# Scores of a query tile issued in one go: four row groups in four PSUM banks, and new instruction orders, in an attention and mixture-of-experts kernel

## The diff under test

The scores of all 16 heads of a query tile are issued together: four bias matmuls and then four 32-row matmuls, one row group to each of banks 0 to 3. The second half of a tile's banks waits for the subtraction of the second half of the tile before. The attention loops go by tiles instead of halves on PE, ACT and DVE. The product of values for both halves is issued at the end of a tile's turn, after a dummy matmul. The transpose of the attention output and its projection move from bank 7 to the second half of the bank of value products (`PV_BANK`, bank 6); products of values wait for the residual that reads it. The transpose of the normalised rows and the logits stay in bank 7, one tile later. Routing of the first set moves from the start of step 10 to the end of the turn of tile 5, its ranks to the turn of tile 6. The dummies before the transposes of normalised rows go; one comes before each pair of value products, and two sets at the end. In the tail, the shared expert's down products go by `f` and come ahead of experts 0 and 1 and of the first group's transposes.

```diff
@@ -72,7 +68,8 @@
 XSLOTS = 20
 UPBANKS = 3
-ROUTED = QLAG + 2 * SETS[0][1]
+ROUTED = SETS[0][1] + 2
+RANKED = ROUTED + 1
 def xattn_moe(nc, x, ctx_t, mask, small, wo_r, bo, w_all, out):
...
@@ -299,9 +296,14 @@
             n = SETS[b][1] - SETS[b][0] + 1
             return ps[:, MISC_BANK, 64:64 + n * NE].rearrange("p (t e) -> p t e", e=NE)
-        def chain_bank(q):
-
-            return 3 if q == NT - 2 else MISC_BANK
+        def out_ps(q):
+            return ps[:, 3, 0:P] if q == NT - 2 else ps[:, PV_BANK, 256:256 + P]
+        def norm_ps(q):
+            return ps[:, 3, 0:P] if q == NT - 2 else ps[:, MISC_BANK, 0:P]
         def shared_ps(b, t):
...
@@ -485,7 +487,7 @@
             add_bias(1)
             tables()
             split = SETS[0][1]
+            for q in range(split + 1):
                 root_inverse2(q)
...
@@ -597,31 +598,41 @@
             def copy_rows(q):
                 norm(q, 1, copy_done)
+            def read_v(i):
+                c = 4 * i
+                n = min(4, B * CH - c)
+                act.wait_ge(vt_done, i + 1)
+                act.activation(v_ones[:, c:c + n, :, 0:VH],
+                               ps[:, MISC_BANK, 0:n * P].rearrange("p (c i v) -> p c i v", i=2, v=VH), ACT.Copy)\
+                    .then_inc(vblk_ready, 1)
+            for q in range(NT):
+                if q == 1:
+                    read_v(1)
+                if q == 2:
+                    act.wait_ge(xt_done, NT)
+                    act.activation(xn_t[:, 1, :], ps[:, MISC_BANK, :], ACT.Copy).then_inc(xn_read, 1)
+                if q >= 3:
+                    read_xn2(q - 3)
+                if q >= 2:
+                    read_attn(q - 2)
+                if q == RANKED:
                     gap_exps(0)
+                if q >= 1:
+                    read_transposed(2 * q - 2)
+                exps(2 * q)
+                if q == 0:
+                    read_v(0)
+                if q >= 1:
+                    read_transposed(2 * q - 1)
+                if q == 1:
+                    read_v(2)
+                if q >= 3:
+                    copy_rows(q - 3)
+                if 2 <= q < NT - 1:
+                    norm(q - 2, 0, xn2_done)
+                exps(2 * q + 1)
             def relu(u):
                 act.wait_ge(up_done, u + 1)
...
@@ -645,20 +656,24 @@
                 act.activation(y_sb[:, i % YSLOTS, :], ps[:, Y_BANK[i % 2], 0:D], ACT.Copy,
                                scale=xg[:, i, WT:WT + 1]).then_inc(y_read, 1)
+            read_transposed(NU - 2)
+            norm(NT - 3, 0, xn2_done)
+            read_attn(NT - 2)
+            read_xn2(NT - 3)
             read_transposed(NU - 1)
             relu(0)
+            copy_rows(NT - 3)
             read_attn(NT - 1)
             norm(NT - 2, 0, xn2_done)
             relu(1)
             read_xn2(NT - 2)
             relu(2)
             norm(NT - 1, 0, xn2_done)
             relu(3)
             read_xn2(NT - 1)
+            copy_rows(NT - 2)
             copy_rows(NT - 1)
+            read_group(0)
             for i in range(NTILE):
                 relu(block_of(i))
                 if i == 1:
...
@@ -856,31 +873,36 @@
                 with nc.allow_low_precision("whole numbers below eight"):
                     dve.tensor_reduce(tile_net[:, b, 0:n], tile_cmp[:, 0:n, :], AX_X, ALU.add).then_inc(net_done, 1)
+            for q in range(NT):
+                scores_max(2 * q)
+                if q == RANKED:
                     read_ranks(0)
                     count_extra(0)
+                scores_sub(2 * q)
+                if q >= 2:
+                    residual(q - 2)
+                if 2 <= q < NT - 1:
+                    residual_stats(q - 2)
+                scores_max(2 * q + 1)
+                scores_sub(2 * q + 1)
+                if q == NT - 1:
+                    residual_stats(q - 2)
+                if q == 0:
                     dve.wait_ge(x_in[1], 16)
                     layer_norm_stats(0, x_sb, 1)
+                if q == 1:
                     layer_norm_apply(1, 0, x_sb, xn, 1)
+                if q >= 3:
+                    top_of(q - 3)
+                if q == ROUTED:
+                    route(0)
+                if q >= 1:
+                    attention_out(q - 1)
+                if q == RANKED:
                     weigh(0)
+                if q == RANKED + 1:
                     nets(0)
             def square(u):
                 dve.wait_ge(relu_done, u + 1)
                 if u >= HSLOTS:
...
@@ -896,18 +918,19 @@
                 dve.tensor_tensor(x2[:, first:last, :], bank[:, first % TB:first % TB + last - first, :],
                                   x2[:, first:last, :], ALU.add).then_inc(base_done, 1)
+            residual(NT - 2)
+            residual_stats(NT - 2)
+            attention_out(NT - 1)
             top_of(NT - 3)
             square(0)
             residual(NT - 1)
+            residual_stats(NT - 1)
+            square(1)
             top_of(NT - 2)
             square(2)
             top_of(NT - 1)
             route(1)
+            square(3)
             def add_terms(b, first, last, base):
...
@@ -1002,30 +1025,32 @@
             keep_warm(1)
             pe.wait_ge(ident_ready, 2)
-            def scores(k):
-                b, qt, half = k // UPB, k % UPB // 2, k % 2
-                if k < UPB:
+            def scores(q):
+                b, qt = q // TB, q % TB
+                if b == 0:
                     pe.wait_ge(xn_read, qt + 1)
-                    pe.wait_ge(bias_ready, 1 if k < 2 else 2)
-                if k == 0:
+                    pe.wait_ge(bias_ready, 1 if q == 0 else 2)
+                if q == 0:
                     pe.wait_ge(kblk_ready, 1)
-                if k == 1:
                     pe.wait_ge(v_read, 1)
-                if k == UPB:
+                if q == TB:
                     pe.wait_ge(kblk_ready, 2)
                     pe.wait_ge(bias_ready, 3)
                     pe.wait_ge(xn_read, TB + 1)
-                at_least(pe, sub_done, k - 1)
-                for i in range(2):
-                    pe.matmul(heads_of(2 * (k % 2) + i), lhsT=ident_bf[:, :],
-                              rhs=mask_bias[:, b * TB + qt, :].unsqueeze(1).broadcast_to([P, JH, SK]),
-                              start=True, stop=False)
-                q = slice(qt * P, (qt + 1) * P)
-                for i in range(2):
-                    dims = slice((2 * half + i) * RG, (2 * half + i + 1) * RG)
-                    last = pe.matmul(heads_of(2 * (k % 2) + i), lhsT=xn_t[dims, b, q], rhs=kblk[dims, b, :, :],
-                                     start=False, stop=True)
-                last.then_inc(score_done, 1)
+                for half in range(2):
+                    at_least(pe, sub_done, 2 * q - 1 + half)
+                    for i in range(2):
+                        pe.matmul(heads_of(2 * half + i), lhsT=ident_bf[:, :],
+                                  rhs=mask_bias[:, q, :].unsqueeze(1).broadcast_to([P, JH, SK]),
+                                  start=True, stop=False)
+                at = slice(qt * P, (qt + 1) * P)
+                for g in range(2 * H // UH):
+                    dims = slice(g * RG, (g + 1) * RG)
+                    ins = pe.matmul(heads_of(g), lhsT=xn_t[dims, b, at], rhs=kblk[dims, b, :, :],
+                                    start=False, stop=True)
+                    if g % 2 == 1:
+                        ins.then_inc(score_done, 1)
             def transpose_probs(k):
                 pe.wait_ge(exp_done, k + 1)
...
@@ -1043,6 +1068,7 @@
                 b, q, half = k // UPB, k // 2, k % 2
                 pe.wait_ge(pt_read, k + 1)
                 at_least(pe, attn_done, q)
+                at_least(pe, x2_done, min(q, NT - 2))
                 if k == 0:
                     pe.wait_ge(vblk_ready, 2)
                 if k == UPB:
...
@@ -1055,33 +1081,30 @@
             def transpose_attn(q):
                 pe.wait_ge(attn_done, q + 1)
-                if q == 0:
-                    pe.wait_ge(xn_read, TB + 1)
                 if q == NT - 2:
                     pe.wait_ge(sub_done, NU)
-                else:
-                    at_least(pe, top_read, min(q, NT - 2))
-                if q == SETS[0][1]:
-                    pe.wait_ge(rank_read, 1)
-                pe.transpose(ps[:, chain_bank(q), 0:P], attn[:, :], ident[:, :]).then_inc(at_done, 1)
+                pe.transpose(out_ps(q), attn[:, :], ident[:, :]).then_inc(at_done, 1)
             def project_out(q):
                 pe.wait_ge(at_read, q + 1)
                 if q == 0:
                     pe.wait_ge(wo_in, 16)
-                pe.matmul(ps[:, chain_bank(q), 0:D], lhsT=attn_t[:, :], rhs=wo_sb[:, 0:D],
+                pe.matmul(out_ps(q), lhsT=attn_t[:, :], rhs=wo_sb[:, 0:D],
                           start=True, stop=True).then_inc(proj_done, 1)
             def transpose_xn2(q):
```

(173 more changed lines are left out.)

## The program it belongs to

```python
x = x + xattn(ctx, ctx, layernorm(x), mask, Wv, Wk, Wq, Wo, bo)
x = x + moe(layernorm(x), router_w, w_fc, w_proj, shared_fc, shared_proj)

# xattn: x is (2, 512, 128), ctx (2, 77, 128), 16 heads of 8, all float32
energy = einsum('nqhd,nkhd->nhqk', q, k)
energy = where(mask == 0, -1e20, energy)
out = einsum('nhql,nlhd->nqhd', softmax(energy / sqrt(128)), v)
return out.reshape(2, 512, 128) @ Wo.T + bo

# moe: 8 experts, two per token, d_ff 512, and one shared expert
top2 = top_k(softmax(flat @ router_w.T), 2)      # weights made to sum to one
out = sum over e of square(relu(flat @ w_fc[e].T)) @ w_proj[e].T * combine[:, e]
out = out + square(relu(flat @ shared_fc.T)) @ shared_proj.T
```

## Where the time went without the edit

| | before |
|---|---|
| device time, median of 3 runs | 148.53 us (148.22 to 148.65) |
| the profiled execution's own time | 148.41 us |
| its span in the profile | 146.4 us |
| PE busy | 135.4 us (92%) |
| DVE busy | 83.7 us (57%) |
| ACT busy | 74.0 us (51%) |
| POOL busy | 76.9 us (53%) |
| chain of waits: PE, DVE, POOL, DMA, issue, ACT | 60%, 13%, 8%, 6%, 6%, 4% |

### One profiled run, no edit

One profiled execution on the slowest core, in us unless ns is written; L12 is line 12 of the kernel. 1 busy time (PEld: TensorE's weight loads), 2 busy tenths in 40 slices (PEclk: granted clock), 3 DMA queues, 4 the chain that ended last, 5 costly groups with the idle time before them and its releaser, 6 DMA issues.

```text
span 146.4 us, 3068 instructions
## 1 busy us (share of the span) xinstructions
PE 135.4 (92%) x1042; PEld 111.7 (76%) x1047; DVE 83.7 (57%) x218; ACT 74.0 (51%) x154; POOL 76.9 (53%) x125
## 2 busy tenths in 40 slices
PE   6998899999999999999999999999999999999920
PEld 2435777767665767695599999999999999996810
DVE  0779977777687677735779434343333334632533
ACT  3117565665634555655733565565556565555300
POOL 4389952020207577402202777788787877877200
PEclk9999999999999999999999999999999999999997
DMA  4844595599400011196750111299658546600242
GB/s 103 246 137 173 153 276 175 159 284 280 159 0 4 0 41 37 42 260 261 232 205 0 54 51 47 58 310 344 183 177 264 187 146 193 215 26 5 11 168 90
DMA packets 15246, 21.08 MB, mean 144 GB/s; under 512 B 1890, under 2 KB 11238, under 8 KB 15232
## 3 DMA queue, kind: packets, MB, share of 16 engines
q1 hardware_dynamic: 13184, 18.28, 42.0%
q0 software_dynamic: 1472, 2.14, 4.5%
q10 hardware_dynamic: 576, 0.47, 1.0%
HBM read 16.20 MB, written 5.60 MB: 149 GB/s over the span
## 4 chain that ended last, share of the span: by engine, by line
PE 60%; DVE 13%; POOL 8%; DMA 6%; issue 6%; ACT 4%; POOLq 1%; ACTq 0%; DVEq 0%
PE ps L1205 18%; PE ps L1218 18%; PE ps L1052 7%; DVE s_max L737 4%; PE ps L1026 3%; DMA g_area<-y_dram 3%; PE ps L1162 3%; POOL rstd L410 2%; ACT rows L594 2%; PE ps L1190 2%; DMA small_sb<-small 2%; PE ps L1080 2%; POOL slots_dram L527 2%; DMA y_dram<-x_area,g_area 1%; PE ps L1037 1%
## 5 line engine op out<-in xcount | busy, mean ns | idle before, releaser
L888 DVE TENSOR_TENSOR hid<-n_area 128x512 f32<-128x512 f32 x38 | 26.4, 696 | 35.4 <-ACT n_area L629 35.2
L542 POOL DMA_INDIRECT y_dram<-x_area,g_area x30 | 34.8, 1162 | 9.1 <-issue 7.0
L629 ACT ACTIVATE n_area<-ps 128x512 f32<-128x512 f32 x38 | 22.7, 596 | 23.6 <-PE ps L1205 19.2
L527 POOL DMA_INDIRECT slots_dram<-rows,slot x16 | 16.3, 1019 | 13.5 <-DVE rows L809 8.1
L1052 PE MATMUL ps<-v_area,p_area 128*128 128x72 f32 x160 | 19.9, 271 | 0.0
L1052 PEld LDWEIGHTS ps<-v_area,p_area 128*128 128x128 f32 x160 | 19.1, 192 | 0.1
L410 POOL TENSOR_TENSOR rstd<-var_eps,minus_half 128x1 f32<-128x1 f32 x8 | 4.5, 564 | 24.3 <-DVE var_eps L770 24.3
L1205 PE MATMUL ps<-v_area,w 128*128 128x128 f32 x128 | 17.1, 276 | 0.0
L1218 PE MATMUL ps<-w,hid 128*128 128x128 f32 x128 | 16.9, 275 | 0.0
L737 DVE TENSOR_REDUCE s_max<-ps 128x8 f32<-128x616 f32 x16 | 12.7, 796 | 5.9 <-PE ps L1026 5.9
L1205 PEld LDWEIGHTS ps<-v_area,w 128*128 128x128 f32 x128 | 15.6, 192 | 0.0
(11 more groups left out here) (149 smaller groups left out, 178.0 us busy)
## 6 DMA issues: line engine op xcount, KB each, us to landing
p_area<-w_all SPq DMA_DIRECT2D x14, 512.0 KB, 4.3
w<-w_all SPq DMA_DIRECT2D x9, 512.0 KB, 3.9
g_area<-slots_dram SPq DMA_DIRECT2D x7, 264.0 KB, 3.7
slots_dram<-empty SPq DMA_DIRECT2D x1, 1122.0 KB, 8.6
slots_dram<-empty SPq DMA_DIRECT2D x1, 858.0 KB, 7.3
x_area<-x SPq DMA_DIRECT2D x2, 256.0 KB, 3.5
y_dram<-x_area,g_area POOLq DMA_INDIRECT x30
g_area<-y_dram SPq DMA_DIRECT2D x2, 192.0 KB, 2.5
```

Of the source, the lines that this page charges most:

```text
L527: pool.indirect_dma_start(out=slots_dram, out_offset=bass.IndirectOffsetOnAxis(ap=slot[:, k, q:q + 1], axis=0), in_=rows[:, q, k, :], in_o ...
L542: pool.indirect_dma_start(out=y_dram, out_offset=bass.IndirectOffsetOnAxis(ap=xg[:, i, ID:ID + 1].bitcast(U32), axis=0), in_=y_sb[:, i % Y ...
L629: act.activation(r[:, u % RSLOTS, :], ps[:, UP_BANK[u % UPBANKS], :], ACT.Relu).then_inc(relu_done, 1)
L888: dve.tensor_tensor(hid[:, u % HSLOTS, :], r[:, u % RSLOTS, :], r[:, u % RSLOTS, :], ALU.mult)\
```

## Expected

Attention loop bound by PE and PE-DVE waits: six turns save 5.8 us, the first two tiles about 1, the tail gives back about 1.5; the difference of 5 reaches the end, less something, predicting 144.0 us, range 141.3 to 147.6.

## On the chip

The edit cost 2.1% of the run time.

The changed kernel takes 151.69 us (median, 150.43 to 152.46) where the kernel before takes 148.38 us (147.87 to 148.98) measured with it: a ratio of 1.0207, with a 95% interval of 1.0167 to 1.0248. It is slower. The profiled execution took 152.25 us with a span of 150.2 us; before, the span was 146.4 us. Executions of the changed kernel fall into two groups: four took 150.43 to 150.98 us at a mean granted clock of 0.985 to 0.990, and the others took 151.64 us or more at 0.972 to 0.977.

What follows compares the result with a forecast made beforehand.

Steps and rivals of the forecast that it cites:

- The loop: Attention loop: six turns of 6.0 us plus 1 for routing and ranks, 37 us instead of 42.8, saving 5.8.
- A turn of 6.0 us: Attention loop: scores 1.4, maximum and subtraction 1.6, residual 0.3, twenty value products 2.4, semaphores 0.3 us.
- Four row groups: Scores on PE: row-group matmuls issued in one go take 0.75 to 1.3 us, beside 0.5 of bias.
- the first two tiles: Start of the attention loop, ahead of the six turns: should save about 1 us.
- Everything behind is PE's fixed expert work: Behind the loop: only fixed PE work, so the difference of 5 us reaches the end, less something for untidy turns.
- What the tail "gives back": Tail: less PE work between the last value products and the ranks gives back about 1.5 us.
- The way to the other side: Loop turns: idle PE's clock falls to half, turns up to 9 us, end about 154 us; chance of slower 0.11.

## Review

### Why the prediction was wrong

**The outcome.** The forecast was 144.0 us, faster with a chance of 0.83. Measured were 151.69 us against 148.38. The main cause is the order of the tail: the change put expert 0's up products behind the shared down products on PE, while DVE still squares expert tile 0 before it reads the second set's ranks. That read moved from 75.4 to 79.4 us, although the ranks were there no later, and everything that POOL does with the second set of tokens moved with it. With the read put ahead of the square, and the gaps' exponential ahead on ACT, the changed kernel took 148.69 us, 3.0 less. With the old attention loop and only the tail's new order the kernel took 153.11 us, 4.7 more than before.

**The loop: right, a bit too hopeful.** A turn of 6.0 us was forecast and 6.2 measured, against 6.8 to 6.9. Four row groups took 0.73 us, what two had taken (0.72), just under the 0.75 to 1.3 that was forecast. The loop ended 4.5 us earlier, at 58.6 instead of 63.1 us; 6.8 had been expected, 5.8 from the last six turns and 1 from the first two tiles. The six turns took 38.6 us, not 37, and the first two tiles gave 0.2. Part of the 4.5 is work that moved behind the mark, five more transposes of probabilities above all.

**"Everything behind is PE's fixed expert work": this step failed.** From it the forecast concluded that the loop's gain of 5 us reaches the end. The chain of waits gave 60% to PE, and I took PE for the only thing behind the loop. POOL has a queue of its own: 10 sends of the second set and 30 of expert outputs, one every 1.43 us on average, which can't start before the second set's slots and weights are known. It runs without a gap of more than 0.31 us: from the first send to the end of the last took 56.9 us both before and after. From the first send to the end of the span took 67.0 us before (79.4 to 146.4), 66.8 after (83.4 to 150.2), 67.2 with the old loop and new tail (83.9 to 151.1). These 40 sends carried the delay of 4 us to the end. PE's last down products ended at 132.9 us before and 135.5 after, 2.6 later, and POOL's last send began 3.7 us behind them, against 2.4 before. The page's chain of waits takes a second way from the same late read: through the ten sends of rows to the next group of rows that PE needs, for which PE waits 0.17 us at 100.35. How much of the loss would stay with a shorter queue on POOL was not tried.

The Trainium skill says that DMAs issued from GpSimd, indirect ones too, have their descriptors computed by software on its cores ("DMA: Bandwidth & Descriptors", section "SWDGE vs HWDGE vs iDMA"). The trace agrees so far as each send holds POOL itself: 23 of the 40 before for 0.95 to 0.98 us, the others for up to 1.49, with 0.30 between them.

**What the tail "gives back", 1.5 us in the forecast: mis-sized.** Of the loop's 4.5 us, only 0.55 was left when the ranks were issued, 74.40 against 74.95, so 4.0 were given back. Two things made it that much. First, POOL still had sends of the first set to do, because they were routed a turn later; the reciprocal root of the last tile, whose input was there at 67.0 us, ran behind them at 67.9 and took 1.13 us instead of 0.55, and PE idled for 1.92. Second, the granted clock fell from 1.00 to 0.50 for 3.3 us, and 16 down products took 3.64 us; at full clock, with dummies in the idle stretch, they took 2.03. Those dummies alone brought 151.69 to 150.86 us, a difference not clear of noise; on top of the order's repair they brought 148.69 to 147.18, which is.

**The way to the other side: the right mechanism, in the wrong place.** A half clock was named as the strongest danger, in the loop, with 154 us. In the loop it stayed at 1.00. It fell in the tail, and it was the smaller part of the loss: 0.8 us of the median by the dummies, against 3.0 for the order.

**Why not the old tail.** With the old order of the tail on PE and ACT the changed kernel took 153.80 us: the first group's rows, fetched at 69.1 us instead of 60.9, held PE for 5.96 us. The later routing is the price that the new loop pays, and the new tail was fitted to it on PE and ACT, but not on DVE.

**What the loop is worth.** With both repairs, the ranks read first and the dummies in the idle stretch, the changed kernel took 147.18 us, ratio 0.9890 (0.9816 to 0.9964): 1.2 us less than before, of the loop's 4.5. There the first send is 2.7 us earlier than before (76.7 against 79.4), but POOL's queue catches up with PE and waits for it, and PE's last down products end at 131.6 us, 1.3 earlier than before (132.9). So in this kernel PE's fixed work does set the end, as the forecast had it, and the span is 1.1 us shorter (145.3 against 146.4). PE has only that much left of its lead in part because the nine dummies fill 2.1 us in which it waits for the last tile's rows; a shorter wait there was not tried. These are readings of the traces. The order's repair on the kernel before brought no gain (149.81 us; why it was 1.3 longer than the 148.51 beside it is open), so the 1.2 us are not that repair's own; the old loop with the new tail and both repairs, which would show the loop's share alone, was not run.

### What to carry to other kernels

Ask of every queue behind the changed part when it starts and how long it runs without a gap, also where the chain of waits gives it 8%: a queue that runs from one event to the end moves the end by as much as that event moves. When work moves on one engine, walk the fixed order of each other engine and look for instructions that now wait in front of something urgent. When work is moved a turn later in a loop, its end reaches into the tail, which has no next turn to hide a wait, and the idle time may cost the clock as well.

### What the runs showed of the hardware

Four row groups in four banks took the time of two: eight instructions of 32x308 held PE for 0.73 us against 0.72 for four. The Trainium skill gives a measured speedup of 3.07 for four matmuls packed by row groups ("TensorE: Matmul & The Clock Gate", section "Measured speedup vs the span model"). These runs agree in that two more groups cost next to nothing, and have no single group to compare.

The clock's fall is not the same in every execution. After the same idle 1.92 us, one profiled execution ran 16 down products at the half clock, 1.2 GHz, in 3.64 us and another at 2.4 GHz in 2.03. With nine dummies in the stretch it was 1.00 in both profiled executions. In the run with an idle stretch of 5.96 us, up to 72.0 us, it was 0.50 from 71 to 77 us.

A send on POOL takes longer when it starts while DVE is in the middle of a square. In the traces before and after, expert output sends that started with DVE idle took 0.98 to 1.01 us, those that started 0.06 to 0.07 us into a square 1.48 or 1.49, and those about 0.4 us into one 1.13 or 1.14. The ten sends of rows don't show it as clearly, and nothing was run to test the cause. The reciprocal root that took 1.13 us instead of 0.55 also ran beside a square (67.88 us against 67.91).
